# Attention: ones in the empty columns of the value tiles give the denominators, and a shuffle, a logarithm and an exponential divide by them

### What is the reference?

```python
q, k, v = (split(q), split(k), split(v))          # 16 heads of 8
scores = jnp.einsum('...hqd,...hkd->...hqk', q, k) / np.sqrt(DH)
scores = jnp.where(causal, jnp.float32(-1000000000.0), scores)
weights = jax.nn.softmax(scores, axis=-1)
out = jnp.einsum('...hqk,...hkd->...hqd', weights, v)
out = jnp.moveaxis(out, -3, -2).reshape(*in_features.shape[:-1], D)
return out @ Wo.T
...
x = x + _L0_attn_ref(_layernorm(x, axis=-1), L0_attn_Wq, L0_attn_Wk, L0_attn_Wv, L0_attn_Wo)
```

### What was edited?

The value tiles hold, for each head, 32 columns, of which 8 are values. Now columns 16 to 23 hold ones, so that each product of `pv` gives values and denominators in the same 32 rows; odd groups of heads read the tile 8 columns earlier, which puts their values and ones 8 rows lower. The products with a tile of ones go. The PSUM bank holds two halves of 256 columns, each of two groups. `norm` on VectorE copies the denominators' rows over the values' rows by a stream shuffle of the whole bank; ScalarE takes the logarithm and the exponential of its negative; a new step `divide`, one step later in the list, multiplies 512 columns. `out` has two products of 256 columns that accumulate, with weights that hold zeros in the rows of the denominators. To make room, the tile `xn` goes and `prep` normalises in place.

```diff
     return pe.e.matmul(out, a[1], b[0], start=False, stop=stop, skip_group_check=True)
 
 
-LAYOUT["A"] = [("wq", 128, 512), ("wk", 128, 512), ("wv", 128, 128), ("wo", 128, 128), ("ident", 128, 128),
-               ("ones", 128, 128),
+LAYOUT["A"] = [("wq", 128, 512), ("wk", 128, 512), ("wv", 128, 128), ("wo", 128, 256), ("ident", 128, 128),
                ("mean", 128, 128), ("maskq", 128, 256), ("eps", 128, 1),
                ("kones", 128, 1), ("qlow", 128, 1), ("klow", 128, 1)]
 
@@ -168,6 +167,8 @@
                 yield "pv", b - 2, 3
             if b > 1 and j == 1:
                 yield "norm", b - 2, 0
+            if b > 1 and j == 2:
+                yield "divide", b - 2, 0
             if b > 0 and j in (2, 4, 6):
                 yield "pv", b - 1, j // 2 - 1
             if b > 1 and j == 3:
@@ -184,6 +185,7 @@
                 yield "fill", b, j
     yield "pv", B - 1, 3
     yield "norm", B - 1, 0
+    yield "divide", B - 1, 0
     yield "out", B - 1, 0
 
 
@@ -202,9 +204,8 @@
     nmf, nmr = sb([128, 2, 32]), sb([128, 2, 32], F32R)
     nm = sb([128, 2, 8, 4, 32])
     pt = sb([128, SLOTS, 2, 384])
-    xn = sb([128, 512])
     xh, xl = sb([128, 2, 512], F32R), sb([128, 2, 512], F32R)
-    rl, on = sb([128, 256]), sb([128, 2, 256])
+    rl, on = sb([128, 512]), sb([128, 2, 512])
     xc, sq = sb([128, 2, 512]), sb([128, 2, 512])
     mem.close()
     x_src = c.aps["x"].rearrange("(g t p) d -> g p t d", t=8, p=128)
@@ -218,7 +219,7 @@
     score, peak, peak_t = c.new_signal("a_score"), c.new_signal("a_peak"), c.new_signal("a_peak_t")
     shifted, prob, summed = c.new_signal("a_shifted"), c.new_signal("a_prob"), c.new_signal("a_summed")
     normed, out_pe, out_dve = (c.new_signal(f"a_{n}") for n in ("normed", "out_pe", "out_dve"))
-    score_t = c.new_signal("a_score_t")
+    score_t, root = c.new_signal("a_score_t"), c.new_signal("a_root")
 
     misc = c.banks([4, 5])
     pair1, pair2 = c.banks([0]), c.banks([2])
@@ -237,8 +238,11 @@
             sp.e.dma_start(xin[:, g % 2, :, :], x_src[g]).then_inc(*x_in[g % 2](g))
 
     def pool(pool):
-        pool.e.memset(va, 0.0).then_inc(*zero("va"))
+        pool.e.memset(va, 0.0).then_inc(*zero("va0"))
         pool.e.memset(nm, 0.0).then_inc(*zero("nm"))
+        pool.wait_ge(zero, "va0")
+        whole = va.rearrange("p z t (g r) -> p (z t g) r", r=136)[:, :, 0:128]
+        pool.e.memset(whole.rearrange("p a (i n) -> p a i n", n=32)[:, :, :, 16:24], 1.0).then_inc(*zero("va"))
         c.blank(pool)
         for step, b, j in steps_a():
             if step == "p2":
@@ -345,13 +349,10 @@
                 pe.wait_ge(normed, b - 2, "o")
             for a0, a1, t in ((0, 256, 0), (256, 384, 1)):
                 for i in range(4):
-                    cs, p = slice(g * 128 + i * 32, g * 128 + i * 32 + 32), (8 * b + 2 * g + i // 2) % SLOTS
-                    m = pe.e.matmul(ps[32 * i:32 * i + 32, 6 + b % 2, 0:a1 - a0], va[:, s, t0 + t, cs], pt[:, p, i % 2, a0:a1],
-                                    start=(g == 0 and t == 0), stop=(g == 3 and t == 1), skip_group_check=True)
-                for i in range(4):
-                    p = (8 * b + 2 * g + i // 2) % SLOTS
-                    m = pe.e.matmul(ps[32 * i:32 * i + 32, 6 + b % 2, 256:256 + a1 - a0], w["ones"][:, 32 * g:32 * g + 32],
-                                    pt[:, p, i % 2, a0:a1], start=False, stop=(g == 3 and t == 1),
+                    at, p = 136 * g - 8 * (g % 2) + 32 * i, (8 * b + 2 * g + i // 2) % SLOTS
+                    to = 256 * (g // 2)
+                    m = pe.e.matmul(ps[32 * i:32 * i + 32, 6 + b % 2, to:to + a1 - a0], va[:, s, t0 + t, at:at + 32],
+                                    pt[:, p, i % 2, a0:a1], start=(g == 0 and t == 0), stop=(g == 3 and t == 1),
                                     skip_group_check=True)
             m.then_inc(*summed(b, g))
 
@@ -360,8 +361,8 @@
             pe.wait_ge(normed, b, "o")
             pe.wait_ge(*misc.free("out", b))
             for q in range(2):
-                m = pe.e.matmul(ps[:, k, 128 - 128 * q:256 - 128 * q], w["wo"], on[:, b % 2, q * 128:q * 128 + 128],
-                                start=(q == 0), stop=True, skip_group_check=True)
+                m = pe.e.matmul(ps[:, k, 0:256], w["wo"][:, 128 * q:128 * q + 128],
+                                on[:, b % 2, q * 256:q * 256 + 256], start=(q == 0), stop=(q == 1))
             m.then_inc(*out_pe(b))
 
         def fill(b, j):
@@ -406,7 +407,7 @@
                 act.wait_ge(f_dve, u, "xn")
                 if u >= 2:
                     act.wait_ge(feat, u - 2, "wv")
-                act.e.activation(xh[:, z, :], xn, ACT.Copy).then_inc(*f_act(u, "hi"))
+                act.e.activation(xh[:, z, :], xc[:, z, :], ACT.Copy).then_inc(*f_act(u, "hi"))
             elif 3 <= s <= 10:
                 n, g = ("wq", s - 3) if s < 7 else ("wk", s - 7)
                 k = misc.at.get((n, u, g), 0)
@@ -442,7 +443,13 @@
                              scale=float(8 ** -0.5)).then_inc(*prob(b, j))
             pair2.give(("p2", b, j), prob, b, j)
 
-        do = dict(load=load, prep=prep, p2=p2)
+        def norm(b, _):
+            act.wait_ge(normed, b, "d")
+            act.e.activation(rl, rl, ACT.Ln).then_inc(*root(b, "l"))
+            act.wait_ge(root, b, "l")
+            act.e.activation(rl, rl, ACT.Exp, scale=-1.0).then_inc(*root(b, "r"))
+
+        do = dict(load=load, prep=prep, p2=p2, norm=norm)
         for step, i, j in steps_a():
             if step in do:
                 do[step](i, j)
@@ -467,20 +474,18 @@
                 k = misc.at.get(("ln1", u), 0)
                 dve.wait_ge(feat, u, "mean")
                 if u >= 2:
-                    dve.wait_ge(f_dve, u - 2, "xn")
+                    dve.wait_ge(f_act, u - 2, "hi")
+                    dve.wait_ge(f_dve, u - 2, "lo")
                 dve.e.tensor_tensor(xc[:, z, :], xT[:, u * 512:u * 512 + 512], ps[:, k, :],
                                     ALU.subtract).then_inc(*f_dve(u, "xc"))
                 misc.give(("ln1", u), f_dve, u, "xc")
             elif s == 2:
                 dve.wait_ge(f_act, u, "rs")
-                if u >= 1:
-                    dve.wait_ge(f_act, u - 1, "hi")
-                    dve.wait_ge(f_dve, u - 1, "lo")
-                dve.e.tensor_tensor(xn, xc[:, z, :], sq[:, z, :], ALU.mult).then_inc(*f_dve(u, "xn"))
+                dve.e.tensor_tensor(xc[:, z, :], xc[:, z, :], sq[:, z, :], ALU.mult).then_inc(*f_dve(u, "xn"))
                 dve.wait_ge(f_act, u, "hi")
                 if u >= 2:
                     dve.wait_ge(feat, u - 2, "wv")
-                dve.e.tensor_tensor(xl[:, z, :], xn, xh[:, z, :].bitcast(F32),
+                dve.e.tensor_tensor(xl[:, z, :], xc[:, z, :], xh[:, z, :].bitcast(F32),
                                     ALU.subtract).then_inc(*f_dve(u, "lo"))
             elif 3 <= s <= 10:
                 n, g = ("wq", s - 3) if s < 7 else ("wk", s - 7)
@@ -535,22 +540,24 @@
             dve.wait_ge(summed, b, 3)
             if b:
                 dve.wait_ge(normed, b - 1, "o")
-            dve.e.reciprocal(rl, ps[:, 6 + b % 2, 256:512]).then_inc(*normed(b, "r"))
-            dve.wait_ge(normed, b, "r")
+            dve.e.stream_shuffle(rl, ps[:, 6 + b % 2, :], [16 + n % 16 for n in range(32)]).then_inc(*normed(b, "d"))
+
+        def divide(b, _):
+            dve.wait_ge(root, b, "r")
             if b >= 2:
                 dve.wait_ge(out_pe, b - 2)
-            dve.e.tensor_tensor(on[:, b % 2, :], ps[:, 6 + b % 2, 0:256], rl, ALU.mult).then_inc(*normed(b, "o"))
+            dve.e.tensor_tensor(on[:, b % 2, :], ps[:, 6 + b % 2, :], rl, ALU.mult).then_inc(*normed(b, "o"))
 
         def out(b, _):
             k, xx = misc.at.get(("out", b), 0), xT[:, b * 256:b * 256 + 256]
             dve.wait_ge(out_pe, b)
             if b == B - 1:
                 c.prepared(dve)
-            m = dve.e.tensor_tensor(xx, ps[:, k, 0:256], xx, ALU.add)
+            m = dve.e.tensor_tensor(by(xx, 128), by(ps[:, k, 0:256], 128)[:, ::-1, :], by(xx, 128), ALU.add)
             m.then_inc(*(c.ended("A") if b == B - 1 else out_dve(b, "x")))
             misc.give(("out", b), out_dve, b, "x")
 
-        do = dict(load=load, prep=prep, p1=p1, nm_split=nm_split, nm_add=nm_add, norm=norm, out=out)
+        do = dict(load=load, prep=prep, p1=p1, nm_split=nm_split, nm_add=nm_add, norm=norm, divide=divide, out=out)
         for step, i, j in steps_a():
             if step in do:
                 do[step](i, j)
@@ -560,9 +567,11 @@
 
 def pack_a(x):
     p = basics()
-    wo = x["L0_attn_Wo"].T.reshape(4, 4, 8, 128).transpose(1, 0, 2, 3).reshape(128, 128)
-    p.update(wq=by_head(x["L0_attn_Wq"].T), wk=by_head(x["L0_attn_Wk"].T), wv=x["L0_attn_Wv"].T, wo=wo,
-             ones=np.tile(np.kron(np.eye(4, dtype=np.float32), np.ones((1, 8), np.float32)).reshape(1, 128), (128, 1)))
```

(7 more changed lines are left out.)

### Where does the old version spend its time?

How to read it: one execution, slowest core, us unless ns; L and a number is a source line. 1 busy time by engine, 2 the same in 40 slices (tenths; PEclk the granted TensorE clock), 3 DMA queues, 4 the chain that set the end, 5 groups by cost and what they waited for, 6 DMA issues and landing times.

```text
span 3304.6 us, 91798 instructions
## 1 busy us (share of the span) xinstructions
PE 2892.5 (88%) x39014; PEld 1875.3 (57%) x39014; DVE 2390.7 (72%) x4830; ACT 1956.2 (59%) x3543; POOL 1004.3 (30%) x1214
## 2 busy tenths in 40 slices
PE   6999999999648998988668999999999998599994
PEld 4666666665335555555425666566655666388873
DVE  4677777775648898888756787878787775377774
ACT  3454444544437778888536676767766764266651
POOL 0333333221531122221222233333333332255552
PEclk6999999999769999999968999989998988599997
DMA  8377779200143443343010000000000000266666
GB/s 290 153 294 266 270 286 231 64 2 1 39 148 135 140 135 117 127 139 111 33 45 3 8 12 10 11 13 10 11 10 12 12 10 12 84 226 218 223 215 175
DMA packets 161577, 355.34 MB, mean 108 GB/s; under 512 B 13821, under 2 KB 98559, under 8 KB 154896
## 3 DMA queue, kind: packets, MB, share of 16 engines
q1 hardware_dynamic: 147088, 324.02, 28.7%
q0 software_dynamic: 14080, 25.45, 2.3%
HBM read 136.39 MB, written 216.67 MB: 107 GB/s over the span
## 4 chain that ended last, share of the span: by engine, by line
PE 60%; DVE 17%; ACT 14%; issue 5%; DMA 2%; SPq 1%; POOL 1%; DVEq 0%; POOLq 0%; ACTq 0%
PE ps L1566 6%; PE ps L136 5%; PE ps L138 4%; PE ps L137 4%; PE ps L1636 3%; PE ps L349 2%; PE ps L912 2%; PE ps L304 2%; PE ps L310 2%; PE ps L353 2%; PE ps L334 2%; ACT t L1051 2%; ACT t L1049 2%; PE ps L919 2%; PE ps L891 1%
## 5 line engine op out<-in xcount | busy, mean ns | idle before, releaser
L1566 PE MATMUL ps<-t 128*128 128x512 f32 (+1 forms) x608 | 319.5, 694 | 48.1 <-DVE t L2110 16.9
L248 POOL TENSOR_SCALAR_AFFINE_SELECT t<-t 128x512 f32<-128x512 f32 x256 | 168.9, 660 | 565.8 <-ACT t L441 565.8
L441 ACT ACTIVATE t<-ps 128x768 f32<-128x768 f32 x256 | 207.3, 810 | 218.0 <-PE ps L336 218.0
L136 PE MATMUL ps<-t 128*128 128x512 f32 (+1 forms) x660 | 276.3, 419 | 23.7 <-DVE t L527 9.5
L501 DVE TENSOR_REDUCE t<-ps 128x2 f32<-128x512 f32 (+1 forms) x512 | 260.7, 551 | 47.9 <-PE ps L310 47.6
L138 PE MATMUL ps<-t 128*128 128x512 f32 (+1 forms) x660 | 255.2, 387 | 0.0
L137 PE MATMUL ps<-t 128*128 128x512 f32 (+1 forms) x660 | 255.1, 387 | 0.0
L1377 POOL DMA_INDIRECT deltas<-t x92 | 94.4, 1026 | 508.4 <-DVE t L1323 486.2
L2824 POOL DMA_INDIRECT answers<-t x156 | 154.0, 987 | 160.4 <-DVE t L2795 119.0
L2461 POOL TENSOR_TENSOR t<-t 128x128 f32<-128x128 f32 x128 | 65.4, 511 | 414.7 <-ACT t L1950 405.9
L489 DVE SCALAR_TENSOR_TENSOR t<-t,ps 128x512 fp32r<-128x512 f32 x128 | 95.6, 747 | 127.8 <-ACT t L419 66.1
(11 more groups left out here) (441 smaller groups left out, 8018.3 us busy)
## 6 DMA issues: line engine op xcount, KB each, us to landing
paired<-t SPq DMA_DIRECT2D x14, 8384.0 KB, 38.7
t<-experts SPq DMA_DIRECT2D x39, 1536.0 KB, 6.8
sorted<-t SPq DMA_DIRECT2D x22, 1950.0 KB, 8.7
t<-in_wP SPq DMA_DIRECT2D x92, 320.5 KB, 3.4
experts<-t SPq DMA_DIRECT2D x8, 1536.0 KB, 5.6
t<-sorted SPq DMA_DIRECT2D x39, 260.0 KB, 5.8
t<-answers SPq DMA_DIRECT2D x16, 512.0 KB, 6.5
t<-in_wE SPq DMA_DIRECT2D x8, 768.0 KB, 38.2
```

Source lines behind the costliest of these rows:

```text
L136: pe.e.matmul(out, a[0], b[0], start=start, stop=False, skip_group_check=True)
L248: pool.e.affine_select(own, own, [[0, 2], [0, 2], [1, 128]], ALU.is_ge, 0.0, base=0, channel_multiplier=-1).then_inc(*kept(b, j))
L441: act.e.activation(pt[:, p, :, :], ps[:, k:k + 2, 0:384], ACT.Exp, scale=float(8 ** -0.5)).then_inc(*prob(b, j))
L1566: pe.e.matmul(ps[out, k, :], lhs, rhs, start=True, stop=True).then_inc(*e_pe(u, name))
```

### What were the times without the change?

| what | value |
|---|---|
| time, median of 3 runs | 3309.62 us (3302.87 to 3311.01) |
| span of the profiled execution | 3304.6 us |
| busy over the whole span: PE, PEld | 2892.5 us (88%), 1875.3 us (57%) |
| DVE, ACT, POOL | 2390.7 us (72%), 1956.2 us (59%), 1004.3 us (30%) |
| granted TensorE clock, mean of the span | 0.916 |
| products with values (line 349), all 2048 | 136.7 us busy |
| products with ones (line 353), all 2048 | 133.7 us busy |

### Faster or slower?

Slower: a run takes 4.0% more time than it did.

The changed kernel takes 3441.52 us (median of 4, 3429.49 to 3446.87) against 3310.23 us before: a ratio of 1.0401, with a 95% interval of 1.0380 to 1.0421. It is about 131 us slower. The span of its profiled execution is 3437.8 us.

The account below looks back on a forecast made before the run. The prediction took TensorE to bound the attention stage: 128 x 0.75 = 96 us of products removed, about a quarter taken off for longer waits, 75 us net, giving 3234 us, range 3206 to 3264.

Parts of the forecast that it names:

- That work which leaves a busy TensorE leaves the time: Attention stage: TensorE is the bound, so what leaves it leaves the time if VectorE can follow; 96 us removed.
- a quarter off: Attention stage: score products wait longer for the maxima as steps shorten, so 75 us net is left of 96.
- the sum: Attention stage: 96 us less on TensorE, about a quarter taken off for waits, 75 us net, giving 3234 us.
- That the shuffle and two activations fit in the one step by which the division is put off: Attention stage, each sequence: the longer chain fits in that step; only the last sequence pays, about 1 us.
- The 1.26 us for ScalarE: Attention stage, each sequence: ScalarE gains two activations of 631 ns each, 1.26 us.
- The strongest way to the other side: ScalarE stands at the logarithm, delaying exponentials: 4 us a sequence against 3 gained, 3342 us; chance of slower 0.03.
- the gain set against it: Attention stage: the 3 us a sequence gained from products removed from TensorE, against 4 us lost.
- 96 on TensorE: Attention stage: half of each `pv`, 0.75 us, removed for 4 groups and 32 sequences, 128 x 0.75 = 96 us.

### Why was the prediction wrong?

**The main cause.** The change lost 131 us (ratio 1.0401), all of it inside the attention stage, and two costs make up nearly all of it. The first is ScalarE's logarithm and exponential: without these two activations the changed kernel took 3350.2 us instead of 3441.5. In the timeline they stand in ScalarE's order ahead of a copy that VectorE waits for. The second is the missing products, the separate ones for the denominators that the change removed: with fewer products TensorE's waits are no longer filled, and its granted clock falls to half for long stretches. With every value product issued twice, the changed kernel took 3382.1 us, 59 us less, the stage's clock going from 0.80 to 0.95. With both costs taken away at once it took 3325.8 us, 1.0030 of the kernel before (1.0009 to 1.0051).

These four kernels also show how the two act together. Beside the kernel before, the change lost 15 us with both costs away, 41 with only the products missing, 73 with only the activations there, and 131 with both. Over the 15 us that is 26, 58 and 116 us: together the two cost some 32 us more than their sum, so each makes the other worse. The kernel before, with three quarters of its ones products left out and nothing else of the change, took 3344.1 us (+35), so the missing products cost by themselves. Two things stay open. Moving the two activations to a later step, together with two products of TensorE, gave back only some 45 us, so it isn't shown how much of their cost is their place in the order. And the last 15 us fit the wider output product, which wasn't tried alone.

**That work which leaves a busy TensorE leaves the time: the first step that failed.** The prediction read rightly that TensorE was busy for 147.81 us of a stretch of 150, but this doesn't show how much slack the other engines leave. Each step's score products wait for VectorE to have taken the maxima of the step before, as they share one pair of banks. At full clock in both kernels, leaving out three of four groups of ones products shortened a sequence by only 0.7 us, though about 2 us of products were gone. The prediction had taken a quarter off for this; at full clock it was about two thirds.

**The clock: left out of the sum.** The prediction read a granted clock of 0.98 as a fact about the stage; it was a result of the work that was to be removed. With both costs away the stage's clock is 0.98, and with the redundant products taken out of that kernel again it is 0.90. In the kernel before with three quarters of its ones products left out, most sequences at a clock of 1.00 took 21.4 to 22.5 us, one at 0.70 took 28.6 us, and the clock over the stage was 0.88. One such fall came with waits of 0.62 and 1.28 us, a few us apart, and no long gap. The Trainium skill, page "TensorE: Matmul & The Clock Gate", section "A second HAM failure mode: psum-queue depth-cycling", describes a kernel whose TensorE idles briefly and often between groups of products, so that the clock swings between its two levels. This trace agrees: 1.00, then 0.50 for 14 us and more, then 1.00 again. What in the waits lets the clock fall isn't shown; that products which fill them bring it back is.

**That the shuffle and two activations fit in the one step by which the division is put off: wrong.** In the changed kernel a product of TensorE that serves only to keep it busy writes into the bank that the division reads. It waited for the division 30 times, 49.7 us in all and up to 2.9 us at once. The 1.26 us for ScalarE was sized rightly (630 ns each). What was missed is who stands behind it: a copy of ScalarE came late, VectorE idled 1.94 us for it, and VectorE's maxima and division stood behind the step that waited. The Trainium skill, page "TensorE: Matmul & The Clock Gate", section "Architectural detail: the array is 16× 32×32, not 1× 128×128", says that ScalarE and VectorE take their instructions strictly in order. The timeline agrees: the copy started at 522.65 us, as the exponential was ending (at 522.74), and VectorE's waiting step at 523.35.

**The strongest way to the other side was close to this mechanism, and its price was not what was too small.** The prediction named it as ScalarE standing at the logarithm in its order and holding up exponentials, at 4 us a sequence against 3 us gained, and gave it 3342 us and a chance of 0.03 for slower. With the products put back the changed kernel lost 73 us, which is 2.3 us a sequence, less than 4. What took the loss past 3342 us is that the gain set against it didn't come (without the two activations, and with all ones products gone, the kernel was still 41 us slower than the one before) and that the clock fell, which was not in it.

**Sizes.** One group's products of probabilities with values and ones fell by 0.64 us (from 1.50 to 0.86), not 0.75: 82 us in place of 96 on TensorE. The shuffle took 726 ns where 688 was estimated, and the wider product 682. The output product was put at 0 to 0.2 us more a sequence; at full clock its four records take 1.13 us in place of 0.71, so 0.4 us more.

### What carries over to other kernels?

A tensor engine that is 98% busy can still be one wait away from another limit: ask what the next wait is once the work is gone, from the single buffers around it, before counting removed work as gain. Where the granted clock is near 1 in an engine that hardly ever pauses, products that add nothing to the result can be part of the tuning, as the 59 us show that they gave back here, and taking work out has to be weighed with the clock. Work moved to a half idle engine is paid for by what stands behind it in that engine's order, which the engine's busy share doesn't show.

### What was not expected of the hardware?

- In the attention stage the clock fell to 0.50 with waits of no more than 0.62 and 1.28 us ahead of it (the kernel before with fewer ones products), and then stayed there through 14 us of unbroken work, and through 16 us in the changed kernel. At the lower clock the waits vanish, so the profile shows a busier engine (2.00 of 2 us) exactly where it is slowest.
- Redundant products made a kernel faster: the changed kernel took 3382.1 us with every value product issued twice, 3441.5 us without.
- A stream shuffle of 128 x 512 from PSUM took 726 ns, about as long as a product of two operands of that size (682 ns).
